# Layer-norm statistics in two steps, and GpSimd's power two steps behind the sums

### Which function is being tuned?

```python
def _layernorm(x, axis=-1, eps=1e-05):
    m = jnp.mean(x, axis=axis, keepdims=True)
    v = jnp.var(x, axis=axis, keepdims=True)
    return (x - m) / jnp.sqrt(v + eps)
...
x = L0_attn_x
x = x + 0.5 * _L0_ffn_ref(_layernorm(x), ...)    # 8 experts, silu(x@wg) * (x@wu) @ wd, summed
x = x + _L0_attn_ref(_layernorm(x), ...)         # 16 heads of 8, 4 strided sequences
x = x + 0.5 * _L0_ffn_ref(_layernorm(x), ...)
x = x + 0.5 * _L1_ffn_ref(_layernorm(x), ...)    # router, 2 of 16 experts
x = x + _L1_attn_ref(_layernorm(x), ...)
x = x + 0.5 * _L1_ffn_ref(_layernorm(x), ...)
```

### Which lines change?

The function for the statistics is split. `norm_sums` issues the four `bn_stats`; `norm_moments` has the wait for them, the `bn_aggr`, the variance plus epsilon, and the negated mean. `norm_stats` still does both, one after the other, for the callers that keep it. In the closings of FFN and first attention that don't lie beside the second FFN, the sums stay in step 5, behind the H of that step, and the moments go to step 6, behind the H of that step. GpSimd's power and offset (`norm_rstd`) go from its step 5 to its step 7, where they stand behind the low half of the H of step 6.

```diff
--- before.py
+++ after.py
@@ -271,10 +271,17 @@
             return 2 * (r + 1) - (chain(p) is chains["f"])
 
         def norm_stats(v, p, g):
-
-            r, m = nf(p, g), chain(p)
+            norm_sums(v, p, g)
+            norm_moments(v, p, g)
+
+        def norm_sums(v, p, g):
+            m = chain(p)
             for i in range(TG):
                 nc.vector.bn_stats(m.bst[:, i, :], X[:, ds(g * TG + i, 1), :]).then_inc(m.sem["bn"], 1)
+
+        def norm_moments(v, p, g):
+
+            r, m = nf(p, g), chain(p)
             v.wait_ge(m.sem["bn"], (2 * r + 1) * TG)
             carry_v()
             for i in range(TG):
@@ -805,12 +812,14 @@
                     nc.gpsimd.tensor_tensor(HL[:, m % 4, :], H32[:, m % 4, :], HH[:, m % 4, :],
                                             ALU.subtract).then_inc(s["h"], 1)
                 b = ffn_closing(n, "rstd")
-                if b is not None and n not in moe_at:
-                    norm_rstd(pool, *ffn_next(b))
+                if b is None:
+                    b = ffn_closing(n - 2, "rstd")
+                    if b is not None and n - 2 not in moe_at:
+                        norm_rstd(pool, *ffn_next(b))
                 b = ffn_closing(n - 1, "rstd")
                 if b is not None and n - 1 in moe_at:
                     norm_rstd(pool, *ffn_next(b))
-                g = att0_closing(n, "rstd")
+                g = att0_closing(n - 2, "rstd")
                 if g is not None:
                     norm_rstd(pool, 2, g)
                 b = ffn_closing(n, "hi")
@@ -904,13 +913,21 @@
                     norm_lo(v, 0, g, C_BANK)
                 stats = ffn_closing(n, "stats")
                 if stats is not None and n not in moe_at:
-                    ffn_stats(v, s, stats)
+                    v.wait_ge(s["x"], stats + 1)
+                    carry_v()
+                    norm_sums(v, *ffn_next(stats))
                     stats = None
+                b = ffn_closing(n - 1, "stats")
+                if b is not None and n - 1 not in moe_at:
+                    norm_moments(v, *ffn_next(b))
                 g = att0_closing(n, "stats")
                 if g is not None:
                     v.wait_ge(sa["x"], g + 1)
                     carry_v()
-                    norm_stats(v, 2, g)
+                    norm_sums(v, 2, g)
+                g = att0_closing(n - 1, "stats")
+                if g is not None:
+                    norm_moments(v, 2, g)
                 if n in moe_at:
                     if moe_at[n][0] == (-3, 0):
```

### What does the profiler show before the change?

One profiled execution on the slowest core, in us unless ns is written; L12 is line 12 of the kernel. 1 busy time (PEld: TensorE's weight loads), 2 busy tenths in 40 slices (PEclk: granted clock), 3 DMA queues, 4 the chain that ended last, 5 costly groups with the idle time before them and its releaser, 6 DMA issues. The chain is left out here.

```text
span 996.2 us, 18491 instructions; the slowest of 8 cores (994.3 to 996.2 us)
## 1 busy us (share of the span) xinstructions
PE 940.4 (94%) x6405; PEld 420.9 (42%) x6405; DVE 700.0 (70%) x1308; ACT 702.6 (71%) x1231; POOL 692.3 (69%) x726
## 2 busy tenths in 40 slices
PE   5999999999999999999999999989979789999987
PEld 2444433333433334333333354444434336666644
DVE  5795677777787777777786444654457788788675
ACT  5896577666676667666766766665568659999936
POOL 3999567777678777776777855555635448888844
PEclk9999999999999999999999999999999999999999
DMA  8600100000000000000000000000000000000000
GB/s 233 173 1 1 33 1 1 17 17 1 1 18 16 2 1 20 14 2 1 1 1 2 1 1 1 1 1 1 0 1 1 1 1 2 2 2 2 3 1 12
DMA packets 20029, 14.67 MB, mean 15 GB/s; under 512 B 5056, under 2 KB 17248, under 8 KB 19936
## 3 DMA queue, kind: packets, MB, share of 16 engines
q1 hardware_dynamic: 19936, 13.48, 5.2%
HBM read 10.06 MB, written 0.26 MB: 10 GB/s over the span
## 5 line engine op out<-in xcount | busy, mean ns | idle before, releaser
L805 POOL TENSOR_TENSOR HL<-H,HH 128x512 f16<-128x512 f32 x171 | 202.8, 1189 | 161.3 <-ACT HH L762 160.9
L1930 DVE TENSOR_REDUCE MX<-PS 128x2 f32<-128x1024 f32 x128 | 156.0, 1218 | 12.2 <-PE PS L1912 11.7
L750 ACT ACTIVATE SG<-PS 128x512 f32<-128x512 f32 x141 | 84.3, 598 | 96.1 <-PE PS L360 95.5
L1923 ACT ACTIVATE P<-PS 128x1024 f32<-128x1024 f32 x128 | 132.1, 1032 | 25.8 <-PE PS L1906 25.7
L886 DVE SCALAR_TENSOR_TENSOR H<-SG,PS 128x512 f32<-128x512 f32 x115 | 78.7, 684 | 100.3 <-PE PS L360 56.8
L1781 POOL TENSOR_TENSOR PL<-P,PH 128x512 f16<-128x512 f32 x109 | 125.6, 1178 | 24.4 <-ACT PH L1759 22.7
L747 ACT ACTIVATE SG<-PS 128x512 f32<-128x512 f32 x115 | 68.8, 598 | 72.5 <-PE PS L360 71.3
L793 POOL TENSOR_TENSOR H<-H,GE 128x512 f32<-128x512 f32 x85 | 108.1, 1271 | 0.0
L762 ACT CAST HH<-H 128x512 f16<-128x512 f32 x171 | 105.2, 615 | 2.3 <-DVE H L886 2.3
L799 POOL TENSOR_TENSOR HL<-H,HH 128x512 f16<-128x512 f32 x85 | 98.3, 1156 | 6.8
L358 PE MATMUL PS<-XTH,WG 128*128 128x512 f16 x256 | 98.0, 383 | 3.5 <-DVE SG L878 1.5
(11 more groups left out here) (298 smaller groups left out, 2188.6 us busy)
## 6 DMA issues: line engine op xcount, KB each, us to landing
WST<-in_L_ffn_Wg SPq DMA_DIRECT2D x8, 256.0 KB, 5.8
WST<-in_L_ffn_Wu SPq DMA_DIRECT2D x8, 256.0 KB, 5.7
WST<-in_L_ffn_Wd SPq DMA_DIRECT2D x8, 256.0 KB, 8.1
KR<-KQ SPq DMA_DIRECT2D x48, 32.0 KB, 1.9
QA<-KQ SPq DMA_DIRECT2D x48, 32.0 KB, 1.9
X<-in_L_attn_x SPq DMA_DIRECT2D x4, 256.0 KB, 8.0
RMD<-in_L_ffn_down_proj SPq DMA_DIRECT2D x1, 512.0 KB, 8.3
RWQ<-in_L_attn_Wq SPq DMA_DIRECT2D x1, 256.0 KB, 3.9
```

Source lines behind the costliest of these rows:

```text
L750: nc.scalar.activation(SG[:, n % 2, :], PS[:, ffn_bank(n, 0), :], ACT.Tanh, scale=0.5)\
L805: nc.gpsimd.tensor_tensor(HL[:, m % 4, :], H32[:, m % 4, :], HH[:, m % 4, :], ALU.subtract).then_inc(s["h"], 1)
L1923: nc.scalar.activation(P0[:, k % PRING, :, :], PS[:, S0_BANK:S0_BANK + 2, :], ACT.Exp, scale=float(D0) ** -0.5).then_inc(s["p32"], 1)
L1930: nc.vector.reduce_max(MX0[:, u % 2, i, 2 * pair:2 * pair + 2], PS[:, M0_BANK:M0_BANK + 2, :], AX.X)\
```

### How fast was the old version?

| what | us |
|---|---|
| time, median of 3 runs (range) | 997.37 (996.77 to 997.55) |
| profiled execution: time | 998.09 |
| profiled execution: span of the slowest core | 996.2 |
| TensorE busy in the span | 940.4 (94%) |
| VectorE busy | 700.0 (70%) |
| ScalarE busy | 702.6 (71%) |
| GpSimd busy | 692.3 (69%) |

### Did it help?

Run time went up by 2.3%.

| what | before | after |
|---|---|---|
| time, median | 997.46 us | 1021.69 us |
| ratio (95% interval) | | 1.0232 (1.0217 to 1.0246) |
| profiled execution: time | 998.09 us | 1018.23 us |
| profiled execution: span of its slowest core | 996.2 us | 1016.4 us |
| TensorE busy | 940.4 us | 950.1 us |

The change costs 24 us. Every engine runs as many instructions as before, and VectorE, ScalarE and GpSimd are busy for about as long; the time is in waits, and in a TensorE that runs part of its work at a lower clock.

What follows compares the result with a forecast made beforehand. TensorE sets the pace beside the first attention, its 4.7 us of statistics waits being all that can be won; -2.6 us from the split and +2.2 us from late scalings give -0.4 us, 997.0 us, range 993.8 to 1000.4.

Steps and rivals of the forecast that it cites:

- That the power would end late and ScalarE wait: At the first attention closing, power and offset end near 285.5 us, so ScalarE's scaling waits about 1.8 us.
- That the delay would mostly end at the transposes: TensorE's transposes slip about 0.6 us at half of nine closings; their step has no tick; cost 2.2 us.
- That six waits of TensorE, 4.7 us, were for the statistics: From 100 to 850 us, row-maximum waits of 3.2 and gate-product waits of 1.5 us are all the change can win.
- A gain of 2.3 to 3 us from the split: At some nine closings 0.67 us of statistics go behind the next product; the six waits shrink by half or so.
- That GpSimd's idle time in front of its power is off the path: At the closings GpSimd no longer stands still before its power, which is off the path; no size given.
- The strongest case against the forecast: Late scaling delays ScalarE's next activation and exponential; every closing loses about 0.6 us twice, +8 us at worst; slower: 0.23.

### Why was the prediction wrong?

The forecast was 997.0 us, in a range of 993.8 to 1000.4; measured were 1021.69 us.

**Main cause.** The power and the offset on GpSimd moved from step 5 to step 7 of the closing (the work on a group's residual and norm that runs beside the next group's steps), behind the low half of the next-but-one H. The offset is then late, and ScalarE, which takes its queue in order, waits for it 25.7 us in ten closings, with the next exponential and activation behind it. The kernel before with only this move took 1024.43 us; the changed kernel with the power in step 6 took 998.35 us.

**That the power would end late and ScalarE wait: right.** Forecast were 1.8 us at the first attention closing; the trace has 1.58 and 1.57 us on the two cores read. That closing is one of the mildest: the mean of ten is 2.6 us, the longest 3.8 us. One closing was read and taken for all, and nine were counted where ten are changed.

**That the delay would mostly end at the transposes, 0.6 us at half of the closings, 2.2 us in all: this step failed.** The forecast reasoned that the step of the transposes has no attention tick, so it has slack. ScalarE has none there. Behind the four scalings (1.65 us) its queue holds the exponential and the next activation; VectorE's gate product waits for this activation, and TensorE's next gate matmul for the product, since the bank must be read first. In the kernel before that chain already ended in a wait of TensorE of 0.74 us at the second attention closing. There a further delay of ScalarE passes on almost in full: in the changed kernel it waits 3.8 us, and VectorE's product H, followed step by step against the kernel before, falls 3.5 us further behind. Over all ten closings H falls 18.5 us behind beside the 25.7 us of waiting, where the forecast put the cost at 2.2 us; only at the second FFN closing was there slack enough. With the scalings moved behind the next activation 13 of the 24 us came back (1008.53 us), so the chain through ScalarE's queue carries at least these. That run also makes the scaled x later by its own edit, so what late transposes cost in the changed kernel stays open.

**That six waits of TensorE, 4.7 us, were for the statistics: half wrong.** The three for the row maximum (3.2 us) stand at closings, and fell to 2.2 us with the split. The three for the gate product (1.5 us) were released by VectorE, but in the two longest VectorE itself had been waiting for ScalarE's activation, 0.23 us at 280 us and 1.54 us at the second attention closing. The row named the last link of a chain, and read one link further back it was the warning: at these closings TensorE waits for ScalarE.

**A gain of 2.3 to 3 us from the split: not seen beside the kernel before.** With the split and the power in step 6 the time was 998.35 us against 997.36 us of the kernel before in the same comparison (ratio 0.9997 to 1.0019). The row maximum's wait is 1.0 us shorter there, but ScalarE waits 4.0 us for the offset and the moments stand in the next step; which of them takes the gain back was not tried. Beside a kernel without the split and with the power in the same place the split does gain: 5.3 us with the power in step 6 (1003.67 to 998.35 us), and 2.7 us, less than the spread of the runs, with it in step 7 (1024.43 to 1021.69 us).

**That GpSimd's idle time in front of its power is off the path, so that nothing is lost with it: wrong too.** The idle time itself was 9.2 us off the path, but it had a use: it let the power run as soon as the statistics were there. It seems to have had a second: it kept GpSimd from beginning a long elementwise operation while VectorE ran its short ones. With sums and moments together and the power in step 6 the time was 1003.67 us, with a 4-element operation of VectorE taking 1.25 us instead of 0.16 us at three closings; how much of the 6 us this makes was not tried by itself.

**The strongest case against the forecast, which it named and set aside.** It had the right mechanism, a late activation and exponential in every closing, and gave 1.2 us each, 1005 us at worst. It was about 1.9 us each in ten closings. And the stalls brought a second cost that the forecast had no term for, the clock: in one execution a core that fell to half clock three times between 400 and 620 us, and twice more behind that, ended at 1016.4 us, and a core without these five stretches at 1010.7 us.

### What carries over to other kernels?

When an operation moves later in one engine's queue, find who waits for its result, and then read what stands in that engine's own queue behind the wait: that is what is delayed, not only the result's next reader. Follow a wait back until an engine is reached that waited for nobody; the last releaser's name isn't the cause. An engine that stands idle in front of a short operation which others need may be the cheapest way to have it done in time.

### What did the runs show of the hardware?

A short VectorE operation on SBUF can be held until a running GpSimd operation ends. The variance and the negated mean (`tensor_scalar`, 128x4, fp32) took 0.16 to 0.17 us in all ten closings of the kernel before that matter here, in which GpSimd stood waiting or ended its operation within 0.1 us of their start. After the change they took up to 1.25 us: seven of these twenty operations took 0.41 us or more, and each of the seven ended 0.02 to 0.03 us after the GpSimd operation that had begun before it. The timeline of the changed kernel at the second attention closing, and what followed from it:

```profile
397.20 1.16 POOL L812 TENSOR_TENSOR HL<-H,HH 128x512 f16<-128x512 f32 x1 [2.38 <-ACT HH L769]
...
397.31 1.06 DVE L297 TENSOR_SCALAR VEa<-MVa 128x4 f32<-128x4 f32 x1
...
398.36 1.21 DVE L1947 TENSOR_REDUCE MX<-PS 128x2 f32<-128x1024 f32 x1
...
399.83 0.39 PE L1923 MATMUL PS<-QM,KR 32*128 32x512 f16 x2 [1.31 <-DVE MX L1947]
```

The variance (0.17 us alone) ends at 398.37 us, just when GpSimd's low half ends at 398.36 us. The Trainium skill, page "SBUF — State Buffer", section "Who interferes with whom", has `tensor_scalar` among the operations that can take the port pair shared with GpSimd, and says that whoever issues first keeps it for the whole instruction and blocks the other. The trace agrees: GpSimd began 0.11 us earlier, and the operation of VectorE ended with it.

A stall of TensorE costs more than its own length where the clock falls behind it. On core 4 of the changed kernel TensorE was busy 2.1 us of the 4 us between 404 and 408 us, and the granted clock then fell from 2.4 to 1.2 GHz. Over three such stretches between 400 and 620 us this core fell 4.0 us further behind than core 5, which had none there. Cores of the same execution differed in whether it happened: the changed kernel's cores had mean granted clocks from 0.989 to 0.998, those of the kernel before from 0.994 to 0.997.
